# Latent attention: score products of two heads issued together, on two row groups and two banks

## What was changed

The scores of an even head h now make the products of h and h + 1, alternating between the two heads, which lie in neighbouring row groups and go to banks 3 and 4. The wait is now for the exponentials of both earlier heads. Odd steps make no scores. The values stay as they were, one head in each step, two steps behind, with the other products between them.

```diff
@@ at_scores_pe
     if h >= 2:
-        pe.wait_ge(p.at_ex.sem, p.at_ex.at(NH * b + h - 1))
-    r = head_rows(h, NPROD + 2)
+        pe.wait_ge(p.at_ex.sem, p.at_ex.at(NH * b + h))
     for t in range(NB2):
-        ins = pe.matmul(p.bk[3 + h % 2][:, t * S:(t + 1) * S], p.at_kT[par][r, h // HQ, t * P:(t + 1) * P],
-                        p.at_qT2[r, h // HQ, :], start=True, stop=True)
-    ins.then_inc(p.at_s2.sem, 1)
+        for n in range(2):
+            r, q = head_rows(h + n, NPROD + 2), (h + n) // HQ
+            ins = pe.matmul(p.bk[3 + n][:, t * S:(t + 1) * S], p.at_kT[par][r, q, t * P:(t + 1) * P],
+                            p.at_qT2[r, q, :], start=True, stop=True)
+            if t == NB2 - 1:
+                ins.then_inc(p.at_s2.sem, 1)
@@ at_pe_element
     for h in range(NH + LAG):
-        if h < NH:
+        if h < NH and h % 2 == 0:
             at_scores_pe(pe, p, b, par, h)
         if h >= LAG:
             at_values_pe(pe, p, b, par, h - LAG)
```

## The computation

```python
query = qt_c + qt_r                       # heads of projections of x, rotated and not
key = kt_c + kt_r
value = heads(ct_kv @ Wu_v_w + Wu_v_b)
attn = jnp.einsum('bhqd,bhkd->bhqk', query, key) / scale
attn = jax.nn.softmax(attn, axis=-1)
out = jnp.einsum('bhqk,bhkd->bhqd', attn, value)
out = out.transpose(0, 2, 1, 3).reshape(b, s, d_model)
return out @ Wo_w + Wo_b
```

## Baseline

| what | value |
|---|---|
| median of 3 runs | 2079.44 us (2076.29 to 2079.49) |
| profiled execution, its own time | 2083.01 us |
| its span in the trace | 2081.2 us |
| TensorE matmul busy | 1770.3 us (85%) |
| VectorE busy | 1244.6 us (60%) |
| ScalarE busy | 698.9 us (34%) |
| value products, line 1718 | 249.0 us, 1024 records of 387 ns; 10% of the chain |
| score products, line 1706 | 512 records of about 277 ns; 3% of the chain |
| exponentials, line 1880 | 151.1 us, 256 of 597 ns |
| search reductions, line 1972 | 164.5 us, 256 of 687 ns |
| TensorE busy from 1600 to 1631 us, granted clock | 30.25 of 31.00 us, 1.00 |

### One profiled run, no edit

The page is one execution under the profiler, slowest core; times in us unless marked ns, Lnnn a source line. Parts: engine busy times, 40 slices in busy tenths (PEclk is TensorE's granted clock), DMA queues, the critical chain, the costliest instruction groups (busy, mean ns, idle before and its releaser), DMA issues.

```text
span 2081.2 us, 36939 instructions
## 1 busy us (share of the span) xinstructions
PE 1770.3 (85%) x10156; PEld 1324.3 (64%) x10157; DVE 1244.6 (60%) x3919; ACT 698.9 (34%) x1295; POOL 586.2 (28%) x947
## 2 busy tenths in 40 slices
PE   3758994999934599659999969999999998999998
PEld 2647992455533489548888855555555554888887
DVE  2555885455544588746776645556556553566664
ACT  0114551222200255313323314444444443333332
POOL 2653665566347366642132010000000000000000
PEclk9558996989955699869999978999999999899999
DMA  5111212100001212120000000000000000000001
GB/s 203 38 44 51 61 51 83 26 20 20 5 19 43 60 54 61 42 56 17 10 16 14 1 1 1 1 1 0 0 0 0 0 0 1 1 1 0 0 1 41
DMA packets 61927, 54.32 MB, mean 26 GB/s; under 512 B 8595, under 2 KB 55060, under 8 KB 61461
## 3 DMA queue, kind: packets, MB, share of 16 engines
q1 hardware_dynamic: 52214, 34.46, 5.4%
q0 software_dynamic: 8192, 16.79, 2.8%
q10 hardware_dynamic: 1440, 2.10, 0.3%
HBM read 31.82 MB, written 21.50 MB: 26 GB/s over the span
## 4 chain that ended last, share of the span: by engine, by line
PE 68%; issue 9%; DVE 9%; POOL 7%; DMA 2%; POOLq 1%; ACT 1%; SPq 1%; DVEq 1%; another core or an unknown queue 0%; ACTq 0%
PE bk L1718 10%; PE bk L1021 9%; PE bk L582 6%; PE bk L990 5%; PE bk L988 5%; PE bk L989 5%; PE bk L1706 3%; PE bk L575 3%; PE bk L1693 2%; PE bk L999 2%; POOL xs L368 2%; PE bk L1644 2%; PE bk L564 2%; PE bk L565 2%; PE bk L566 2%
## 5 line engine op out<-in xcount | busy, mean ns | idle before, releaser
L112 POOL TENSOR_TENSOR sb_ln_ve<-sb_ln_mv,sb_eps 128x2 f32<-128x2 f32 (+1 forms) x48 | 9.5, 197 | 983.0 <-DVE sb_ln_mv L104 983.0
L1077 ACT ACTIVATE sb_sb_<-bk 128x512 f32<-128x512 f32 x224 | 133.4, 598 | 376.7 <-PE bk L990 371.3
L1972 DVE TENSOR_REDUCE sb_sc<-bk 128x2 f32<-128x512 f32 x256 | 164.5, 687 | 157.1 <-PE bk L1693 153.1
L1718 PE MATMUL bk<-sb_sa,sb_sb_ 128*32 128x256 f32 x1024 | 249.0, 387 | 0.7 <-ACT sb_sc L1867 0.7
L1021 PEld LDWEIGHTS bk<-sb_wd,sb_sc 128*128 128x128 f32 (+1 forms) x1792 | 233.8, 191 | 19.5
L1021 PE MATMUL bk<-sb_wd,sb_sc 128*128 128x128 f32 (+1 forms) x1792 | 235.2, 274 | 0.0
L1880 ACT ACTIVATE sb_sa<-bk 128x512 f32<-128x512 f32 x256 | 151.1, 597 | 184.9 <-PE bk L1706 184.9
L1135 DVE TENSOR_TENSOR sb_sb_<-sb_sb_,bk 128x512 f32<-128x512 f32 x176 | 120.8, 686 | 149.7 <-PE bk L999 116.4
L1138 DVE TENSOR_TENSOR sb_sc<-sb_sb_,bk 128x512 f32<-128x512 f32 x224 | 153.2, 686 | 37.2 <-PE bk L990 30.7
L582 PE MATMUL bk<-sb_w2c,sb_sb_ 128*128 x1152 | 152.1, 275 | 0.0
L368 POOL DMA_INDIRECT xs<-sb_xn,sb_send_row x128 | 129.1, 1008 | 81.6 <-DVE sb_send_row L357 44.6
(11 more groups left out here) (295 smaller groups left out, 3604.8 us busy)
## 6 DMA issues: line engine op xcount, KB each, us to landing
sb_sc<-xs SPq DMA_DIRECT2D x144, 64.0 KB, 1.9
ys<-sb_sc SPq DMA_DIRECT2D x36, 256.0 KB, 2.3
xs<-sb_xn,sb_send_row POOLq DMA_INDIRECT x128
out<-sb_X SPq DMA_DIRECT2D x1, 2048.0 KB, 8.7
sb_sa<-w SPq DMA_DIRECT2D x1, 1792.0 KB, 13.6
sb_sc<-w SPq DMA_DIRECT2D x1, 1792.0 KB, 17.7
sb_sa<-w_gu SPq DMA_DIRECT2D x1, 1760.0 KB
xs<-sb_zeros SPq DMA_DIRECT2D x24, 64.0 KB, 17.3
```

The lines of the kernel that those rows point to most:

```text
L1077: act.activation(p.sg[0:m, c % 2, :], p.bk[c % 2][0:m, :], ACT.Silu).then_inc(p.silu_d.sem, 1)
L1718: ins = pe.matmul(o, p.at_v[:, par, t, a, :], p.at_e[:, a % 4, t * S:(t + 1) * S], start=(t == 0), stop=(t == NB2 - 1))
L1972: dve.tensor_reduce(p.at_m[:, t, :].rearrange("p (q r) -> p q r", r=HQ)[:, q:q + 2, pair % HQ], p.bk[SEARCH_BANKS[f % 3]][:].rearrange("p ...
```

## Timing with the edit

The edit saved 1.6% of the run time.

The changed kernel takes 2045.16 us (median of 7 runs, 2041.66 to 2048.7) where the kernel before takes 2077.94 us (8 runs). The ratio is 0.9844, with a 95% interval of 0.9832 to 0.9856. The profiled execution took 2049.01 us, its span 2047.2 us.

A forecast was written before the change was run, and what follows sets the result against it. TensorE was taken to bound the latent attention stage, except from projection to key transposes (VectorE). About 2.0 us in fifteen elements, 30 us, plus 5 us in the last make 35 us off 2079: 2045 us, range 2036 to 2061.

The forecast's parts named there:

- The sum: Latent attention stage: about 2.0 us less in each of fifteen elements, 30 us, plus 5 us in the last, 35 us.
- The score products of heads 5, 7, 11 and 13, 1.53 us: TensorE's chain per element: heads 5, 7 and 13 give 0.43 us each, head 11 gives 0.24, together 1.53 us.
- The reason given for them: Score products on TensorE: two heads in two row groups take the time of one, so the odd head's slot disappears.
- its way to a slower kernel: Products do not overlap; heads 14 and 15 wait one exponential per element, 16 x 0.6 = 10 us: 2089 us; slower 0.04.
- By the timeline these end before TensorE arrives, narrowly for the pair of heads 14 and 15: Pair's wait: both earlier exponentials (597 ns each) end before TensorE arrives, narrowly for 14 and 15, behind the maxima copy.
- The end of the element: Last three value products (1.81 us) no longer wait for an exponential; projection follows last search reduction, so 0.45 us gained.
- Heads 1 and 3: Ahead of the key transposes, where VectorE sets the time: their removed slots only lengthen TensorE's wait before the keys.
- The last element: No searches or DVE chain: neighbouring heads' values become adjacent, ScalarE's two exponentials per pair set the pace; estimated 5 us.

## Looking back

### Why the prediction was right in the total, and where its steps failed

**The main cause.** The attention stage, from its first score product to its last output product, became 34.8 us shorter (503.3 to 468.5 us in the profiled executions, which differ by 34.0 us; the ratio of the medians is 0.9844). It has two parts. With both heads of each pair put on one row group (the even head's scores made twice, the odd head's left out), and the number, order, banks and waits of the products kept, the stage took 490.5 us. So 22.0 us come from two row groups working at once, and 12.8 us from having a pair's products in one place: fewer visits to the score products, and values of neighbouring heads that become adjacent (these two are shown together, not apart). About 1.0 us of the 22.0 is luck with the clock: the run with one row group had the lower granted clock at the start of the stage, as the kernel before had, and a run of the change with each pair issued head by head, which had it too, took 469.5 us. Both heads were never put into one bank, so what the second bank adds is not shown.

**The sum.** The stage works through sixteen batch elements. Forecast were 35 us less: 2.0 us for each of fifteen elements and 5 us for the last. Measured, between the projections and from the traces: 1.78 us for each of thirteen elements (31.89 to 30.10), 3.5 us for the first (30.90 to 27.39 us from its first scores to its projection), 2.9 us for the fifteenth (29.96 to 27.09) and 5.25 us for the last (24.99 to 19.74 us from its first scores to the turning of its output): 34.8 us in all. The total was right; the terms were off both ways, so that it fits within 0.2 us is in part luck. The first element got more for three reasons. No product of an earlier element stands between its values of heads 0 and 1, which run side by side in 1.74 us where they took 1.92 and 1.78 us apart. Its key transposes do not wait for VectorE. And in the profiled execution the granted clock was 0.84 in its first 4.6 us where the kernel before had 0.51 over 6.9 us (1.00 is 2.4 GHz; 0.51 is nearly all of the stretch at the lower level, 1.2 GHz), though TensorE had stood idle for the same 0.69 us ahead of it in both; the run with each pair issued head by head had the same element time but the lower clock at the start, and its stage was 1.0 us longer.

**The score products of heads 5, 7, 11 and 13, 1.53 us.** The prediction took their slots, the pieces of the chain that they fill, to vanish: 1.53 us in each element. They did: a pair stands at 0.43 us alone (between products of 128 rows) and 0.24 us behind searches (the products of 24 rows for the next element's row maxima), as one head did before, and the odd head has no piece in the chain.

**The reason given for them failed in part.** The prediction said: "So two heads in two row groups should take the time of one, and the odd head's slot disappears." It credited the whole 0.43 us to the row groups. With one row group for both heads a lone pair took 0.66 us, not 0.86. A lone slot of two products is 2 x 0.11 us of work and 0.21 us that are paid once for each change from products of 128 rows to the scores. The row groups save the 0.22, grouping saves the 0.21, whatever the row groups are. For the same reason its way to a slower kernel, "the four products do not overlap, so nothing is gained", did not hold: on one row group the stage was still 12.8 us shorter and the kernel took 0.9948 of the time before (0.9932 to 0.9965).

**"By the timeline these end before TensorE arrives, narrowly for the pair of heads 14 and 15" failed.** This was the step on the wait for both earlier exponentials. ScalarE copies the turned maxima ahead of the exponential of head 13; that ended at 1583.59 us, when the searches beside which the scores should have run had begun at 1583.38. The pair cost 0.26 us where head 14 alone had cost 0.02. With the copy moved behind that exponential the pair cost 0.02 us again and an element took 29.84 us instead of 30.10.

**The end of the element.** 0.45 us were forecast from the last searches to the projection; 0.53 us came (2.41 to 1.88 us). The three last heads' values now run in 1.08 us instead of 1.81, and the last search reduction sets the projection, which waits 0.37 us for it: the cap was rightly named. None of this needs two row groups: with both heads on one, the stretch also took 1.88 us. The account of an element is then 1.53 + 0.53 - 0.24 = 1.82 us, against 1.78 measured.

**Heads 1 and 3.** The prediction counted nothing for them, and that was right in the loop. With heads 0 to 3 issued one at a time again, thirteen elements took 391.28 us, against 391.31. How they bring nothing was told wrongly: the wait ahead of the keys was to grow, and it did not (the transposes waited 0.76 us before, 0.59 after). The pair of heads 2 and 3 took the room with a wait of its own, 0.58 us, for the exponential of head 1.

**The last element.** 5.25 us came against 5, an estimate that was given without a working. Its first reason held: values of two heads stand next to each other (eight records in 1.06 us, where four took 1.05). Its second, that ScalarE's two exponentials set the pace, held only in small part: they hold the next pair back by 0.17 to 0.24 us at three places, 0.6 us in 19.74. Most of the gain does not need the row groups: with both heads on one row group, the last element took 20.8 us from its first scores to the turning of its output, against 25.0 before and 19.7 after.

### What to carry to other kernels

Read a short product's slot as work plus a part paid once per visit: here 0.11 us for each product and 0.21 us for coming from products of 128 rows. So where such products stand alone, bringing two heads' together pays even on one row group (0.66 us in place of 0.86); behind products of their own kind it did not (0.46 us for four, 0.24 for two). Count then what the merged group has to wait for: a wait for the later of two exponentials cost 0.24 us an element only because an unrelated copy stood ahead of it. And take the gain from each stretch by what ends it: two of the eight pairs brought nothing in the loop, since they lay ahead of a VectorE chain, and at the end of the element a reduction took over.

### What was not expected of the hardware

TensorE does not hold up a product behind one of another row group that is waiting. Two searches on two row groups, issued group by group, then a score product of a third group, started together in the kernel before: the first product of each search at 1603.84 us, the score product, fifth in the program, at 1603.85, and the second product of each search only at 1604.06. With each pair issued head by head, its four score products took 0.43 us, as when alternating. The Trainium skill, "TensorE: Matmul & The Clock Gate", Step-by-step: what each phase is for, says that only weight loads are pulled ahead and products stay in program order; within a row group this trace agrees, between row groups these starts differ from it, and the measurement decides. With ScalarE's copy of the turned maxima moved behind the exponential of head 13, products of four row groups (two searches and two score heads, eight products) ran in 0.45 us.
